# Depthwise taps, level sums, Mamba residual and token routing changed in a one-core network kernel

**Profile.** How to read it: one execution, slowest core, us unless ns; L and a number is a source line. 1 busy time by engine, 2 the same in 40 slices (tenths; PEclk the granted TensorE clock), 3 DMA queues, 4 the chain that set the end, 5 groups by cost and what they waited for, 6 DMA issues and landing times. The chain is left out here.

```text
span 12110.6 us, 151066 instructions
## 1 busy us (share of the span) xinstructions
PE 9901.6 (82%) x43935; PEld 4099.9 (34%) x43935; DVE 8979.5 (74%) x12311; ACT 7320.5 (60%) x12613; POOL 7375.6 (61%) x6570
## 2 busy tenths in 40 slices
PE   2734888888888888888888889938988868888888
PEld 1311333333333333333333345522345532222222
DVE  7976999999999999999999965563244434444444
ACT  1365666676676766667666657724555545555555
POOL 2403888888888888888888865612222224444445
PEclk9867999999999999999999999979988879999999
DMA  3345555554555545554555432215411124545445
GB/s 137 118 167 190 171 168 171 176 175 168 173 173 176 171 168 175 176 168 168 173 173 176 167 104 93 94 38 192 160 50 47 44 61 113 121 116 126 117 115 118
DMA packets 301756, 1692.36 MB, mean 140 GB/s; under 512 B 43746, under 2 KB 108399, under 8 KB 251759
## 3 DMA queue, kind: packets, MB, share of 16 engines
q1 hardware_dynamic: 296580, 1681.87, 43.2%
q10 hardware_dynamic: 4394, 1.13, 0.0%
HBM read 1440.40 MB, written 216.76 MB: 137 GB/s over the span
## 5 line engine op out<-in xcount | busy, mean ns | idle before, releaser
L1446 POOL TENSOR_TENSOR mb_hC<-mb_state,mb_C 128x448 f32<-128x448 f32 x3584 | 4021.4, 1134 | 809.1 <-DVE mb_state L1267 786.3
L1374 PE MATMUL mb_pY<-mb_hC,ident 128*128 128x448 f32 x7168 | 3265.5, 541 | 0.5 <-POOL mb_hC L1446 0.4
L1267 DVE TENSOR_TENSOR_SCAN mb_state<-mb_dA,mb_state,mb_pB 128x448 f32<-128x448 f32 x2688 | 3034.3, 1134 | 1.0
L1150 ACT ACTIVATE mb_dA<-mb_delta,Aneg 128x448 f32<-128x448 f32 x3136 | 1970.5, 657 | 465.8 <-DVE mb_delta L1242 410.6
L1251 DVE TENSOR_TENSOR mb_pB<-mb_pB,mb_du 128x448 f32<-128x448 f32 x3136 | 1909.8, 609 | 9.3 <-PE mb_pB L1365 8.0
L2654 POOL TENSOR_TENSOR me_t<-me_t,me_y 128x448 f32<-128x448 f32 x896 | 1049.5, 1171 | 1225.9 <-DVE me_y L2643 1225.9
L1365 PE MATMUL mb_pB<-mb_bc,sel_bc 96*128 96x448 bf16 x3136 | 1112.5, 355 | 632.3 <-DVE mb_state L1267 628.3
L2544 ACT ACTIVATE me_hid<-me_pH,moe_b 128x448 f32<-128x448 f32 x1792 | 1032.7, 630 | 921.3 <-PE me_pH L2490 920.9
L1374 PEld LDWEIGHTS mb_pY<-mb_hC,ident 128*128 128x128 f32 x7168 | 1370.8, 191 | 382.1 <-issue 267.5
L2643 DVE SCALAR_TENSOR_TENSOR me_y<-me_pY,moe_b,me_cwide 128x448 f32<-128x448 f32 x896 | 611.7, 683 | 1141.4 <-PE me_pY L2499 1118.8
L1365 PEld LDWEIGHTS mb_pB<-mb_bc,sel_bc 96*128 96x128 bf16 x3136 | 300.9, 96 | 2278.0 <-issue 2138.3
(11 more groups left out here) (496 smaller groups left out, 16104.2 us busy)
## 6 DMA issues: line engine op xcount, KB each, us to landing
mb_C<-mamba_c SPq DMA_DIRECT2D x896, 896.0 KB, 4.4
me_cwide<-expert_weights SPq DMA_DIRECT2D x224, 896.0 KB, 10.1
mb_B<-mamba_c SPq DMA_DIRECT2D x224, 448.0 KB, 3.7
xe_x<-in_x_dram SPq DMA_DIRECT2D x16, 1568.0 KB, 6.5
dw_x<-in_x_dram SPq DMA_DIRECT2D x16, 1568.0 KB, 9.1
h_conv<-dw_h SPq DMA_DIRECT2D x16, 1568.0 KB, 6.1
hs_h<-h_conv SPq DMA_DIRECT2D x16, 1568.0 KB, 7.1
h_pointwise<-pw_h SPq DMA_DIRECT2D x16, 1568.0 KB, 5.1
```

Source lines behind the costliest of these rows:

```text
L1150: a.activation(dA[:, k % NDA, :], delta[:, g % 2, :], ACT.Exp, scale=S.Aneg[:, n:n + 1]).then_inc(exp_r, 1)
L1267: v.tensor_tensor_scan(h[:, n, :], *terms, h[:, n, CH - 1:CH] if g % NCH > 0 else 0.0, ALU.mult, ALU.add)\
L1374: pe.matmul(pY[:, 0:CH], S.ident[:, :], prod[:, J % NPR, :], start=False, stop=(n == N_ST - 1)).then_inc(y_r, 1)
L1446: g_eng.tensor_tensor(prod[:, J % NPR, :], h[:, n, :], cs[:, n, :], ALU.mult).then_inc(prod_r, 1)
```

**Starting point.**

| what | before |
|---|---|
| time, median of 3 runs (us) | 12111.29 (12109.84 to 12114.19) |
| profiled execution: its time, its span (us) | 12112.33, 12110.6 |
| mean granted clock of TensorE in it | 0.941 |
| busy: TensorE, VectorE, ScalarE, GpSimd (us) | 9901.6, 8979.5, 7320.5, 7375.6 |
| 233 to 341 us (depthwise, 4 pairs): TensorE, VectorE busy, granted clock | 77.54, 107.48 of 108; 0.84 |
| 1300 to 7100 us (Mamba): TensorE, VectorE, GpSimd busy, granted clock | 5110.59, 5715.61, 5008.36 of 5800; 0.99 |
| 8004 to 8200 us (routing): VectorE busy | 168.22 of 196 |
| highest rate of transfers in a slice of Mamba, 3700 to 3900 us | 344 GB/s |

**Reference program.**

```python
# x: (32, 64, 56, 56) float32
def block0(x):                       # quantised separable convolution
    h = qconv2d(x, dw_w, dw_b, groups=64)       # 3x3 depthwise; input, weight, bias in 8-bit levels
    h = relu(range_bn(h))                       # quantises h, needs the sum of its levels
    h = qconv2d(h, pw_w, None)                  # 1x1, 64 -> 64
    return relu(range_bn(h))
def mamba(x):                        # per image, after a group norm; 3136 positions, 128 x 16 states
    state = deltaA * state + deltaBu;  y = sum_n(state * C)
    return out_proj((y + u * D) * silu(res)) + x        # + x: the residual
def routed_ffn(x):                   # after linear attention
    w = x @ wr + br                             # one number a token
    sel = top_k(w, 3136 // 2)[:3136 // 2 - 1]   # per image
    return x with w * ffn(x) at the tokens sel, plus x
# then window attention and a feed-forward layer of 8 experts
```

**Change tried.** Five parts. In `depthwise`, ScalarE no longer scales the taps into SBUF; the bias goes into `dw_edge`, and VectorE reads the taps from PSUM. `level_sums` has its loops unrolled, three load buffers, and writes the levels straight into `keep`. In `mamba`, `xres` has 128 partitions, one half per image in turn, and the next image's residual is copied in during the fifth chunk of the image before. `route_tokens` tests three thresholds above the present one at a time, on 128 partitions (32 images x 4), two bits a step, and TensorE adds the flags. `start_counts` ahead of `level_sums` is gone.

```diff
+                s.on(v.tensor_scalar(rows[:, :, :], rows[:, :, :], S.qw[:, 9:10], None, ALU.add))
+                s.done(v)
...
                 def finish(t, half, b):
-                    for c in range(NCH):
-                        a.wait_ge(sum_r, two_back(t, c, NB) + 1)
-                        a.wait_ge(acc, NCH * t + c + 2)
-                        a.activation(tt[:, c % NB, :], pI[c % NB][:, 0:CH], ACT.Identity, bias=S.qw[:, 9:10],
-                                     scale=scale).then_inc(t_r, 1)
+                    pass
...
+                def add_taps(t, b, c):
+                    v.wait_ge(acc, NCH * t + c + 2)
+                    v.wait_ge(f_r, NCH * t + c + 2)
+                    v.scalar_tensor_tensor(ht[:, b, cols(c)], pI[c % NB][:, 0:CH], scale, ht[:, b, cols(c)], ALU.mult,
+                                           ALU.add).then_inc(sum_r, 1)
...
                         if c > 0:
-                            v.wait_ge(t_r, NCH * t + c + 1)
-                            v.wait_ge(f_r, NCH * t + c + 1)
-                            v.tensor_tensor(ht[:, b, cols(c - 1)], ht[:, b, cols(c - 1)], tt[:, (c - 1) % NB, :], ALU.add)\
-                                .then_inc(sum_r, 1)
-                    v.wait_ge(t_r, NCH * t + NCH + 1)
-                    v.wait_ge(f_r, NCH * t + NCH + 1)
-                    v.tensor_tensor(ht[:, b, cols(NCH - 1)], ht[:, b, cols(NCH - 1)], tt[:, (NCH - 1) % NB, :], ALU.add)\
-                        .then_inc(sum_r, 1)
+                            add_taps(t, b, c - 1)
+                    add_taps(t, b, NCH - 1)
                     v.wait_ge(sum_r, NCH * t + NCH + 1)
...
-                            pe.wait_ge(t_r, two_back(t, c, NB) + 1)
+                            pe.wait_ge(sum_r, two_back(t, c, NB) + 1)
...
+    NB = 3
+    lev, summed = S.sem(f"{tag}_levels"), S.sem(f"{tag}_summed")
+    loaded = S.sems(f"{tag}_loaded", NB)
     with ExitStack() as ctx:
-        ht = ctx.enter_context(nc.sbuf_tensor(f"{tag}_h", [P, 2, HW], F32))
-        ku = ctx.enter_context(nc.sbuf_tensor(f"{tag}_k", [P, 2, HW], U8))
+        ht = ctx.enter_context(nc.sbuf_tensor(f"{tag}_h", [P, NB, HW], F32))
         junk = ctx.enter_context(nc.sbuf_tensor(f"{tag}_junk", [P, 2, HW], BF16))
-        start_counts(nc, S)
...
-                with sp.Fori(0, S.NP // 2) as k:
-                    for b in range(2):
-                        sp.wait_ge(free, 2 * k + b + 2)
-                        sp.dma_start(ht[:, b, :], S.pair(src_pairs, 2 * k + b)).then_inc(loaded[b], 16)
+                for t in range(S.NP):
+                    after(sp, lev, t - NB + 1)
+                    sp.dma_start(ht[:, t % NB, :], S.pair(src_pairs, t)).then_inc(loaded[t % NB], 16)
 
             @block.scalar
             def _(a):
-                a.sem_inc(free, 2)
-                with a.Fori(0, S.NP // 2) as k:
-                    for b in range(2):
-                        t = 2 * k + b
-                        a.wait_ge(loaded[b], 16 * k + 17)
-                        a.wait_ge(junk_s, t + 2)
-                        a.activation(ku[:, b, :], ht[:, b, :], ACT.Identity, bias=qp[:, 3:4],
-                                     scale=qp[:, 1:2]).then_inc(lev, 1)
-                        a.wait_ge(lev, t + 2)
-                        a.sem_inc(free, 1)
+                for t in range(S.NP):
+                    if keep is None:
+                        after(a, summed, t - 1)
+                    a.wait_ge(loaded[t % NB], 16 * (t // NB + 1))
+                    a.activation(levels(t), ht[:, t % NB, :], ACT.Identity, bias=qp[:, 3:4], scale=qp[:, 1:2]).then_inc(lev, 1)
 
             @block.vector
             def _(v):
-                v.sem_inc(junk_s, 2)
-                with v.Fori(0, S.NP // 2) as k:
-                    for b in range(2):
-                        t = 2 * k + b
-                        v.wait_ge(lev, t + 2)
-                        v.wait_ge(junk_s, t + 2)
-                        v.tensor_scalar(junk[:, b, :], ku[:, b, :], 1.0, None, ALU.mult, ALU.add,
-                                        accum_out=S.ksum[:, bass.ds(t, 1)])
-                        if keep is not None:
-                            v.tensor_copy(keep[:, bass.ds(t, 1), :].rearrange("p a n -> p (a n)"), ku[:, b, :])
-                        v.drain().then_inc(junk_s, 1)
+                for t in range(S.NP):
+                    v.wait_ge(lev, t + 1)
+                    after(v, summed, t - 1)
+                    v.tensor_scalar(junk[:, t % 2, :], levels(t), 1.0, None, ALU.mult, ALU.add, accum_out=S.ksum[:, t:t + 1])\
+                        .then_inc(summed, 1)
+                v.drain().then_inc(summed, 1)
+                v.wait_ge(summed, S.NP + 1)
...
-        x0, xn, xres = sb("x0", [P, HW]), sb("xn", [P, HW + 2]), sb("xres", [C, HW])
+        x0, xn, xres = sb("x0", [P, HW]), sb("xn", [P, HW + 2]), sb("xres", [P, HW])
...
+        def side(b):
+            return slice(C * (b % 2), C * (b % 2) + C)
...
                 sp.wait_ge(x0_r, NCH * (b + 1))
-                after(sp, stored, 16 * b)
-                sp.dma_start(xres[:, :], x0[0:C, :]).then_inc(xres_in, 16)
+                after(sp, stored, 16 * (b - 1))
+                after(sp, xres_in, 16 * b)
+                sp.dma_start(xres[side(b), :], x0[0:C, :]).then_inc(xres_in, 16)
 
             def store(b):
                 sp.wait_ge(added, NCH * b + NCH)
-                sp.dma_start(x1[b:b + 1, :, :].rearrange("a c n -> c (a n)"), xres[:, :]).then_inc(stored, 16)
+                sp.dma_start(x1[b:b + 1, :, :].rearrange("a c n -> c (a n)"), xres[side(b), :]).then_inc(stored, 16)
...
-                if q == 1 and b > 0:
-                    keep(b)
+                if q == 4 and b + 1 < S.B:
+                    keep(b + 1)
                 spread_c(g, 3)
             store(S.B - 1)
             sp.wait_ge(stored, 16 * S.B)
+            sp.wait_ge(xres_in, 16 * S.B)
...
-                a.activation(xres[:, cols(g % NCH)], pU[0:C, 0:CH], ACT.Copy).then_inc(added, 1)
+                a.activation(xres[side(g // NCH), cols(g % NCH)], pU[0:C, 0:CH], ACT.Copy).then_inc(added, 1)
...
-                pe.matmul(pU[0:C, 0:CH], S.ident[0:C, 0:C], xres[:, cols(g % NCH)], start=True, stop=False)
+                pe.matmul(pU[0:C, 0:CH], S.ident[side(g // NCH), side(g // NCH)], xres[side(g // NCH), cols(g % NCH)], start=True, stop=False)
...
+    WAYS = 4
+    SHIFTS = list(range(30, -1, -2))
+    st, loaded, stored, sum_ps, pat = (S.sem(f"rt_{x}") for x in ("step", "loaded", "stored", "passed_sum", "pattern"))
...
+        @block.sync
+        def _(sp):
+            for j in range(WAYS):
+                sp.dma_start(w[B * j:B * j + B, :], w_all).then_inc(loaded, 16)
+            sp.wait_ge(stored, 1)
+            sp.dma_start(m_all, m[:, :]).then_inc(stored, 16)
+            sp.wait_ge(stored, 17)
+        @block.gpsimd
+        def _(g):
+            g.iota(way[:, :], [[0, 1]], base=0, channel_multiplier=1).then_inc(pat, 1)
+            g.iota(diff[:, :], [[-1, P]], base=P, channel_multiplier=1).then_inc(pat, 1)
+        @block.tensor
+        def _(pe):
+            for i in range(len(SHIFTS)):
+                pe.wait_ge(st, flagged(i))
+                pe.matmul(ps[:, 0:1], same[:, :], flag[:, :], start=True, stop=True).then_inc(sum_ps, 1)
+        @block.vector
+        def _(v):
+            s = Step(st)
+            s.on(v.memset(code[:, :], 0))
+            s.on(v.memset(ones[:, :], 1.0))
+            v.wait_ge(pat, 2)
+            s.on(v.tensor_scalar(way[:, :], way[:, :], B.bit_length() - 1, None, ALU.logical_shift_right))
+            s.on(v.tensor_scalar(diff[:, :], diff[:, :], B - 1, None, ALU.bitwise_and))
+            s.done(v)
+            s.on(v.memset(way[0:B, :], WAYS - 1))
+            s.on(v.tensor_scalar(same[:, :], diff[:, :], 0.0, None, ALU.is_equal))
+            s.done(v)
+            for i, shift in enumerate(SHIFTS):
+                s.on(v.tensor_scalar(ways[:, i:i + 1], way[:, :], shift, None, ALU.logical_shift_left))
+            s.done(v)
+            s.on(v.memset(same[0:B, :], 0.0))
+            s.done(v)
+            def threshold():
+                s.on(v.tensor_scalar(fbits[:, :], trial[:, :], 31, -1, ALU.arith_shift_right, ALU.bitwise_xor))
+                s.done(v)
+                s.on(v.tensor_scalar(fbits[:, :], fbits[:, :], -2 ** 31, None, ALU.bitwise_or))
+                s.done(v)
+                s.on(v.tensor_tensor(fbits[:, :], fbits[:, :], trial[:, :], ALU.bitwise_xor))
+                s.done(v)
+            low = fbits[:, :].bitcast(F32)
+            v.wait_ge(loaded, 16 * WAYS)
...
+            for i, shift in enumerate(SHIFTS):
+                s.on(v.tensor_tensor(trial[:, :], code[:, :], ways[:, i:i + 1], ALU.bitwise_or))
+                s.done(v)
+                threshold()
+                v.tensor_scalar(junk[:, :], w[:, :], low, 0.0, ALU.is_ge, ALU.add, accum_out=cnt[:, 0:1])
```

(93 more changed lines are left out.)

**Estimate beforehand.** VectorE was taken to set the pace in three of the four changed stretches. Savings of 125 + 28 + 68 + 76 = 297 us gave 11,814 us, 8 times in 10 between 11,765 and 11,870.

**Effect.** Change in run time: -2.4%.

The kernel takes 11814.07 us (median of 4 runs, 11812.05 to 11819.96) against 12110.57 us, a ratio of 0.9757 with a 95% interval of 0.974 to 0.9774: 296.5 us less. The profiled execution took 11819.96 us and has a span of 11818.0 us, 292.6 us less than the span before; TensorE's mean granted clock is 0.953.

What follows compares the result with a forecast made beforehand.

Steps and rivals of the forecast that it cites:

- The four causes: Depthwise additions stretched beside GpSimd, level-sum copy and load waits, Mamba's late residual, and the number of routing steps.
- four terms: Savings forecast by stage: depthwise 125 us, level sums 28, Mamba 68, routing 76, together 297 us.
- 27 us a pair: Depthwise, old kernel: VectorE busy 107.48 of 108 us, taken as four image pairs.
- VectorE's three terms: Depthwise, new work per pair: 14 x 0.60 us, two reductions 6.75, padding 1.8; given as 17.1 us.
- 15.5: Depthwise: the number of image pairs forecast to save 8.1 us each, 125 us in all.
- both cases: Depthwise: TensorE's clock may rise with denser work (17.5 us a pair) or stay (20).
- The 344 GB/s: Level sums: the transfer rate at which both were to end, about 4.7 us a pair.
- the 2 us forecast for the start blocks: Level sums: 2 us saved for the start blocks, beside 15 + 11 us for the two sums.
- The rival: Mamba: xres copy delays C rows over 12 us in 31 images, costing 370 us; chance of slower 0.02.
- the term: Mamba: the early residual load ends VectorE's 68.4 us idle behind TensorE's waits for xres, saving 68 us.

**Why the prediction was right, and where its terms were not.**

The forecast was 11,814 us and the kernel takes 11,814.07 us. The four causes that it named were at work; that the total fits to a microsecond is luck, because three of four terms were off by 24 to 41 us and cancelled: depthwise 84 instead of 125, level sums 55 instead of 28, Mamba 92 instead of 68, routing 74 instead of 76, and 12 us lost among the experts in the profiled run. No single cause makes the 296 us; the largest is Mamba's residual, which no longer arrives late, with 92 us of the stage; with its load put back in the old place the stage was 76.7 us longer again.

**Depthwise, cause.** The claim was that VectorE's addition of two SBUF tiles stretches beside GpSimd and the form with a PSUM operand does not. It is shown. With the depthwise part alone put back the kernel took 11900.66 us, 86.6 more, and the addition 1999 ns in the mean. A different instruction on the same two SBUF tiles took 2000 ns; with GpSimd's two operations cut to one row the original addition took 613 ns. The old kernel shows the mechanics, first GpSimd's timeline, then VectorE's:

```profile
287.41 5.41 POOL L752 TENSOR_TENSOR dw_rows<-dw_xpad 128x3136 f16<-128x3136 f16 x1 [14.34 <-PE dw_pB L780]
292.90 5.90 POOL L754 TENSOR_TENSOR dw_rows<-dw_rows,dw_xpad 128x3136 f16<-128x3136 f16 x1
...
288.33 4.97 DVE L729 TENSOR_TENSOR dw_h<-dw_h,dw_scaled 128x448 f32<-128x448 f32 x1
293.22 0.67 DVE L723 SCALAR_TENSOR_TENSOR dw_h<-dw_pB,dw_c,dw_edge 128x448 f32<-128x448 f32 x1
293.82 5.47 DVE L729 TENSOR_TENSOR dw_h<-dw_h,dw_scaled 128x448 f32<-128x448 f32 x1
299.20 0.67 DVE L723 SCALAR_TENSOR_TENSOR dw_h<-dw_pB,dw_c,dw_edge 128x448 f32<-128x448 f32 x1
```

GpSimd's operation ends at 292.82 us and the addition, begun at 288.33, at 293.30, 0.48 us later, less than the 0.61 us of an addition alone; so again at 298.80 and 299.29 (0.49 us). The addition waits until the operation ends, it is not slowed. The old kernel has 30 additions beside a GpSimd operation, and each ended 0.48 or 0.49 us behind it. The read of PSUM between them keeps its 0.67 us. The Trainium skill, "SBUF — State Buffer", section "SBUF: two separate sides", says the same: a VectorE operation with two SBUF inputs and a GpSimd operation take one pair of ports in turn, each for a whole instruction. The trace agrees. The padding, with one tensor input, waited as well in the one place where it ran beside GpSimd: 3.96 us instead of 1.85, in both kernels.

**Depthwise, size.** 27 us a pair was read off a window of 108 us taken to hold four pairs; a window says nothing of a period, and the starts of the padding give 25.74, so that window held 4.2. The 1993 ns were taken for seven additions a pair; the group has six, and the seventh, on its own line, took 612. VectorE's three terms add up to 16.95 us and were written as 17.1; the new trace has 17.1 (204.74 us busy in 12 pairs). The new pair was put at 18.9 us and takes 19.62. Neither VectorE (17.1 us of work) nor TensorE (7 chunks of 2.29 us, 16.0, at the full clock) fills it: with the taps' tiles freed by VectorE, behind its chunk sums, TensorE waits 1.97 us between pairs (31.1 us in 12 pairs, with its waits inside them), and in the next pair VectorE waits up to 1.02 us a chunk for TensorE. GpSimd has no part: with its work cut to one row, the new kernel's pair stayed at 19.62 us. With the old code and GpSimd cut down, where ScalarE frees the taps' tiles, a pair took 16.52 us. And 83.6 us are 13.7 of the 6.12 us that a pair gains, not 15.5: in the old kernel 14 pairs have two additions of 4.9 to 5.5 us each, the first pair has one of 4.5, and the last, with no work of GpSimd beside it, none.

**TensorE's clock in the depthwise stage** rose from 0.83 to 0.95 with the denser work (181.73 and 221.96 us busy in the same 255 us). The forecast named both cases.

**Level sums.** They were expected to end at the rate of transfers, and do: 0.92 of the DMA engines' time is busy. The rate was mis-sized. The 344 GB/s was the highest seen in Mamba; here the levels of two pairs start 3.77 us apart ((596.5 - 539.9) / 15 in the first sums), which is 1.6056 MB / 3.77 us = 426 GB/s, and the mean over the stage is 384. A peak of another stage is no bound. The Trainium skill, "DMA: Bandwidth & Descriptors", section "Where 436 GB/s comes from", gives 435 GB/s as the ceiling of the fabric and says that for transfers between HBM and SBUF a lower one, about 358 GB/s, binds. These loads come from DRAM and ran above that, at 426 and 384 in the mean, and just under the first figure; the measurement decides. No run separates the third load buffer from the unrolled loops and the dropped copy, nor the 2 us forecast for the start blocks.

**Mamba.** The wait for the residual ended, and ScalarE, GpSimd and the C rows kept their slack, as forecast: no wait for a C row shows after the change, though the copy now runs beside the next image's load. The rival, a delay of C rows by over 12 us an image, did not happen. The step that was mis-sized is the price of a late residual: the term took the 68.4 us that VectorE idled ahead of one instruction, 2.2 us an image; an image became 2.90 us shorter. With the residual loaded in its old place but with two halves, the kernel took 11902.82 us, and an image 2.47 us more than in the changed kernel; the halves alone are worth 0.43. What the term left out comes behind the wait. After TensorE's 2.1 us wait in the old kernel its granted clock stood at 0.68 for 5.4 us (a mean of the levels of 1.2 and 2.4 GHz), and in the 6 us behind that, while TensorE worked off what was late, VectorE's scans, normally 1.57 us apart, came 1.62, 1.70 and 1.94 us apart; these gaps hardly show as waits:

```profile
3745.10:3747.30 2.20, 0.10 (x1) 0.00 (x1) 2.20 (x4) 0.17 (x1) 2.20 (x3) 1.00 0.92 292
3747.30:3752.70 5.40, 5.37 (x10) 2.01 (x10) 3.99 (x6) 5.38 (x11) 4.75 (x6) 0.68 0.05 20
```

The wait and the lower clock can be told apart, because in 7 of the 60 image changes with a wait (30 in the old kernel, 30 with the load put back) the clock did not fall. With a wait of 1.86 us an image took 186.17 us where the clock stayed up and 187.34 where it fell; with waits of 1.64 and 1.66 us, 185.94 and 187.13; with 1.45 and 1.42 us, 185.76 and 186.89; the changed kernel takes 185.6. So a wait alone cost less than its length, and the lower clock 1.1 to 1.2 us more. In the old kernel the clock fell in 27 of the 30, which makes the clock's share at least some 31 us of the 92 (an estimate, 27 times 1.15 us; where the clock stayed low for longer the image was longer still). "TensorE: Matmul & The Clock Gate" in the Trainium skill, section "Part 1: The HAM clock gate", has the two levels and says that the lower one follows idleness; the trace agrees in kind, with the fall behind a wait of 2.2 us, though not behind each wait.

**Routing.** 16 steps of 5.81 us instead of 32 of 5.39, against a forecast of 5.75: 79.6 us. Four loads instead of one gave back 5.7 us (from the first load to the first comparison 10.4 us instead of 4.7), against 4 forecast. With level sums and routing put back together the kernel took 11935.3 us, and the routing 73.9 us more. The comparison costs the same on 128 partitions (3479 ns) as on 32 (3467).

**The 12 us of the experts** are not explained. That code did not change, and from its first matmul to the end it took 2246.4 to 2258.7 us in the eight profiled kernels, the changed one the longest. The kernel that differs from it only in where the residual is loaded took 2247.2, and the profiled execution was the slowest of the four of the changed kernel (11812.05 to 11819.96 us), so an effect of the execution is the more likely; no run was spent on it.

**What to carry to other kernels.**

When two engines take turns at the ports of SBUF, moving one operand of a short instruction to PSUM frees it from the long instructions beside it; look for a group whose mean is several times its median. Count the gain in periods read from the starts of one recurring instruction, not from the busy time of a window. A buffer that a later consumer frees is a shorter ring: the engine that is taken out of a chain may have been the one that let the producer run on. What a wait on TensorE costs depends on its clock behind it: two waits of 1.86 us made an image 0.6 and 1.8 us longer.

**What the runs showed of the hardware.**

- A VectorE instruction with both tensor inputs in SBUF, tensor_tensor and scalar_tensor_tensor alike, waited for a whole GpSimd operation of 5.4 to 5.9 us (up to 5.47 us instead of 0.61); with one input in PSUM it took 0.67 to 0.68 us beside the same operations. A tensor_scalar with its one tensor input in SBUF, uint8 to float16, waited in the one case seen (3.96 us instead of 1.85).
- A wait of TensorE of only 2.2 us, in a stage where it is otherwise busy for 88% of the time, was followed by 7 us at a granted clock of 0.51 in one case and 5.4 us at 0.68 in another. Waits as short as 1.4 us were followed by the lower level (1.2 GHz), others of up to 1.86 us were not; of two equal waits the one with the lower clock behind it cost 1.2 us more.
- Loads of 1.6 MB on one queue, three deep, ran at 426 GB/s; two deep, in the second level sums of the kernel before, they started 5.4 us apart, 297 GB/s. The depth was not changed alone.
